# Dispatch transposes one step later, a layer norm inside the combination loop, and queries projected tokens-on-partitions

### Which function is being tuned?

```python
# soft mixture of experts (layer 0)
x = _layernorm(x, norm_g, norm_b)
se = _layernorm(slot_embeds, slot_g, slot_b) * scale
logits = jnp.einsum('bnd,esd->bnes', x, se)
dispatch = jax.nn.softmax(logits, axis=1)
combine = jax.nn.softmax(logits.reshape(x.shape[0], x.shape[1], -1), axis=-1)
slots = jnp.einsum('bnd,bnes->besd', x, dispatch)
gate = jax.nn.gelu(jnp.einsum('besd,edf->besf', slots, Wg) + bg[None, :, None, :], approximate=False)
up = jnp.einsum('besd,edf->besf', slots, Wu) + bu[None, :, None, :]
eout = jnp.einsum('besf,efo->beso', gate * up, Wd) + bd[None, :, None, :]
return jnp.einsum('bns,bso->bno', combine, eout.reshape(eout.shape[0], -1, eout.shape[-1]))

x = _layernorm(x + _L0_ffn_ref(x, ...), axis=-1)

# second attention (layer 1), 16 heads of 8
q = x @ Wq + bq
kv = (x @ Wkv_down + bkv_down) @ Wkv_up + bkv_up
q, k = apply_rope(q), apply_rope(k)
...
```

### What does the change do?

Dispatch: the exponentials' buffer has three tiles instead of two, and transposes and products follow three and four steps behind the logits. Combination: the first batch goes slot block by slot block over four tiles at once, in four PSUM banks (two taken over from the experts), and the other batches may run three tiles ahead of the sums. The norm of batches 0 to 2 (statistics, root, scaling) and its transposes are issued inside this loop, and that of batch 3 behind it; the phase `norm_rows` after it is gone, and the load of the attention's bias table moves into `prepare1`. Preparation: queries come from four matmuls per batch with the tokens as the stationary operand, straight to tokens on partitions; their bias is a broadcast tile, added by VectorE where it copied before, and the projection with features on partitions, ScalarE's bias and the four transposes are gone.

```diff
@@ -751,10 +751,10 @@
 def dispatch0(nc, xn, xnT, seT, LT, slotsT, mx, ident, gain, shift, loads):
 
 
-    L_T, L_M = 2, 3
+    L_T, L_M = 3, 4
     PER = 2 * ST
     with Phase(nc, "d0") as ph:
-        DI = ph.sb("dispatch", [P, 2, T])
+        DI = ph.sb("dispatch", [P, 3, T])
         DT = ph.sb("dispatchT", [P, 2, NB, P])
         nmax, sums, rsum = (ph.sb(n, [P, 2, 1]) for n in ("nmax", "sums", "rsum"))
         s_vm, s_ta = ph.sem("slot_maxima"), ph.sem("copied_a")
@@ -776,7 +776,7 @@
             wait(nc.tensor, s_n, i * PER + u + 1)
             copied(nc.tensor, i * PER + u - 1)
             for n in range(NB):
-                last = nc.tensor.transpose(TB[u % 2][:, n, :], DI[:, u % 2, n * P:(n + 1) * P], ident[:, :])
+                last = nc.tensor.transpose(TB[u % 2][:, n, :], DI[:, (i * PER + u) % 3, n * P:(n + 1) * P], ident[:, :])
             last.then_inc(s_T, 1)
 
         def mix(i, u):
@@ -834,8 +834,8 @@
         def exps(i, u):
             wait(nc.scalar, s_mx, i * PER + u + 1)
             wait(nc.scalar, s_r, i * PER + u - 1)
-            wait(nc.scalar, s_T, i * PER + u - 1)
-            nc.scalar.activation(DI[:, u % 2, :], LG[u % 2][:, :], ACT.Exp, bias=nmax[:, u % 2, :],
+            wait(nc.scalar, s_T, i * PER + u - 2)
+            nc.scalar.activation(DI[:, (i * PER + u) % 3, :], LG[u % 2][:, :], ACT.Exp, bias=nmax[:, u % 2, :],
                                  accum_out=sums[:, u % 2, :]).then_inc(s_e, 1)
 
         def keep(i, u):
@@ -851,7 +851,8 @@
 
         def normalise(i, u):
             wait(nc.gpsimd, s_r, i * PER + u + 1)
-            nc.gpsimd.tensor_tensor(DI[:, u % 2, :], DI[:, u % 2, :], rsum[:, u % 2, :].broadcast_to([P, T]),
+            d = DI[:, (i * PER + u) % 3, :]
+            nc.gpsimd.tensor_tensor(d, d, rsum[:, u % 2, :].broadcast_to([P, T]),
                                     ALU.mult).then_inc(s_n, 1)
 
         with nc.Block() as block:
...
@@ -908,10 +909,16 @@
         EO = [ph.ps(f"out{k}", [P, B // 2, D]) for k in range(2)]
         Y = [ph.ps(f"y{k}", [P, T]) for k in range(2)]
         MT, LOW = Y
+        Y += [u[:, :, :].rearrange("p k c -> p (k c)") for u in U]
         s_g, s_h, s_m, s_d, s_o = (ph.sem(n) for n in ("gated", "gelu", "times", "down", "out_"))
         s_mt, s_nm, s_sp, s_low, s_sub, s_ex = (ph.sem(n) for n in (
             "maxima_turned", "maxima", "maxima_spread", "maxima_kept", "lowered", "exped"))
         s_xn, s_one, s_y, s_rc, s_ad = (ph.sem(n) for n in ("x_normed", "ones_in", "mixed", "recip", "added"))
+        s_std, s_rstd, s_off, s_nv, s_na, s_xt = (ph.sem(n) for n in (
+            "roots", "rstd_", "off_", "normed_v_", "normed_a_", "x_turned"))
+        s_xc = ph.sem("x_copied")
+        XT = [g[:, :, :].rearrange("p k c -> p (k c)") for g in G]
+        PARTS = (slice(0, 3 * NB), slice(3 * NB, NT))
 
         def gate_up(n):
             wait(nc.tensor, s_w[n % R], (n // R + 1) * 48)
@@ -949,18 +956,66 @@
                                         start=True, stop=True)
             last.then_inc(s_sp, 1)
 
+        def mix_first(pe):
+
+            wait(pe, s_o, E0)
+            wait(pe, s_one, 1)
+            wait(pe, s_low, B)
+            for k in range(ST):
+                wait(pe, s_ex, k + 1)
+                for u in range(NB):
+                    last = nc.tensor.matmul(Y[u][:, 0:D + 1], LT[:, k, u * P:(u + 1) * P], eout[:, k, 0, :],
+                                            start=(k == 0), stop=(k == ST - 1))
+                    if k == ST - 1:
+                        last.then_inc(s_y, 1)
+
         def mix(t):
             b, u = divmod(t, NB)
-            if t == 0:
-                wait(nc.tensor, s_o, E0)
-                wait(nc.tensor, s_one, 1)
-                wait(nc.tensor, s_low, B)
             wait(nc.tensor, s_ex, (b + 1) * ST)
-            wait(nc.tensor, s_ad, t - 1)
+            wait(nc.tensor, s_ad, t - 3)
             for k in range(ST):
-                last = nc.tensor.matmul(Y[t % 2][:, 0:D + 1], LT[:, b * ST + k, u * P:(u + 1) * P], eout[:, k, b, :],
+                last = nc.tensor.matmul(Y[t % 4][:, 0:D + 1], LT[:, b * ST + k, u * P:(u + 1) * P], eout[:, k, b, :],
                                         start=(k == 0), stop=(k == ST - 1))
             last.then_inc(s_y, 1)
+
+
+        def turn_x(b):
+            wait(nc.tensor, s_nv, b + 1)
+            wait(nc.tensor, s_na, b + 1)
+            if b == 0:
+                wait(nc.tensor, s_m, E0)
+            wait(nc.tensor, s_xc, b - 1)
+            for n in range(NB):
+                last = nc.tensor.transpose(XT[b % 2][:, n * P:(n + 1) * P], x_nat[:, b * NB + n, :], ident[:, :])
+            last.then_inc(s_xt, 1)
+
+        def root(i):
+            norm.sems["mean_var"].wait(nc.scalar, PARTS[i].stop)
+            nc.scalar.activation(norm.std[:, PARTS[i]], norm.mv[:, PARTS[i], 1], ACT.Sqrt, bias=epsc[:, 0:1]).then_inc(s_std, 1)
+
+        def invert(i):
+            wait(nc.vector, s_std, i + 1)
+            nc.vector.reciprocal(norm.rstd[:, PARTS[i]], norm.std[:, PARTS[i]]).then_inc(s_rstd, 1)
+            wait(nc.vector, s_rstd, i + 1)
+            nc.vector.scalar_tensor_tensor(out=norm.off[:, PARTS[i]], in0=norm.mv[:, PARTS[i], 0], scalar=-1.0,
+                                           in1=norm.rstd[:, PARTS[i]], op0=ALU.mult, op1=ALU.mult).then_inc(s_off, 1)
+
+        def normed_v(b):
+            for t in (b * NB, b * NB + 1):
+                last = nc.vector.tensor_scalar(x_nat[:, t, :], x_nat[:, t, :], norm.mv[:, t, 0:1], norm.rstd[:, t:t + 1],
+                                               ALU.subtract, ALU.mult)
+            last.then_inc(s_nv, 1)
+
+        def normed_a(b):
+            wait(nc.scalar, s_off, 1 + b // 3)
+            for t in (b * NB + 2, b * NB + 3):
+                last = nc.scalar.activation(x_nat[:, t, :], x_nat[:, t, :], ACT.Identity, bias=norm.off[:, t:t + 1],
+                                            scale=norm.rstd[:, t:t + 1])
+            last.then_inc(s_na, 1)
+
+        def x_turned_out(b):
+            wait(nc.scalar, s_xt, b + 1)
+            nc.scalar.activation(turned[:, b * T:(b + 1) * T], XT[b % 2][:, :], ACT.Copy).then_inc(s_xc, 1)
 
 
         def gelu(n):
@@ -1015,10 +1070,10 @@
             wait(nc.vector, s_y, t + 1)
             if t == 0:
                 wait(nc.vector, s_xn, NT)
-            nc.vector.reciprocal(rsum[:, t % 4, :], Y[t % 2][:, D:D + 1]).then_inc(s_rc, 1)
+            nc.vector.reciprocal(rsum[:, t % 4, :], Y[t % 4][:, D:D + 1]).then_inc(s_rc, 1)
             wait(nc.vector, s_rc, t + 1)
             x = x_nat[:, t, :]
-            nc.vector.scalar_tensor_tensor(out=x, in0=Y[t % 2][:, 0:D], scalar=rsum[:, t % 4, :], in1=x,
+            nc.vector.scalar_tensor_tensor(out=x, in0=Y[t % 4][:, 0:D], scalar=rsum[:, t % 4, :], in1=x,
                                            op0=ALU.mult, op1=ALU.add).then_inc(s_ad, 1)
 
         def state(t):
@@ -1045,8 +1100,12 @@
                         spread_max(n - 1)
                     if n:
                         down(n - 1)
-                for t in range(NT):
+                mix_first(pe)
+                for t in range(NB, NT):
                     mix(t)
+                    if t > 3 * NB:
+                        turn_x(t - 3 * NB - 1)
+                turn_x(B - 1)
 
             @block.scalar
             def _(a):
@@ -1056,6 +1115,16 @@
                         keep_max(n - 1)
                 for j in range(NE):
                     exps(j)
+                nc.scalar.activation(norm.warm[:, :], epsc[:, 0:1], ACT.Sqrt)
+                root(0)
+                for b in range(B - 1):
+                    normed_a(b)
+                    if b:
+                        x_turned_out(b - 1)
+                x_turned_out(B - 2)
+                root(1)
+                normed_a(B - 1)
+                x_turned_out(B - 1)
 
             @block.gpsimd
             def _(g):
@@ -1084,13 +1153,24 @@
                         add(t)
                     if t:
                         state(t - 1)
+                    if t == 3 * NB:
+                        norm.aggregate(nc.vector, 3 * NB)
+                        invert(0)
+                        for b in range(B - 1):
+                            normed_v(b)
+                norm.aggregate(nc.vector, NT)
+                invert(1)
+                normed_v(B - 1)
+    norm.stated = norm.aggregated = 0
+    for n in ("stats", "mean_var"):
+        norm.sems[n].done(NT)
 
 
 
 RS = 4 * HD1
 
 
-def prepare1(nc, xT, ident, qsT, ksT, vN, inf, bias, ones, wq, wd, wu, bu, cos, sin, s_w):
+def prepare1(nc, xT, ident, qsT, ksT, vN, inf, bias, ones, wq, bq, wd, wu, bu, cos, sin, s_w, loads):
 
 
 
...
@@ -1110,11 +1190,11 @@
         rs = ph.sb("rs", W4)
         prod = ph.sb("prod", W4)
         score, gate, gate2 = (ph.sb(n, [P, NB, H1]) for n in ("score", "gate", "gate2"))
-        PQ, PN, PC = ph.ps("pq", [P, T]), ph.ps("pn", [P, T]), ph.ps("pc", [P, T])
```

(31 more changed lines are left out.)

### What did one profiled run look like?

One profiled execution on the slowest core, in us unless ns is written; L12 is line 12 of the kernel. 1 busy time (PEld: TensorE's weight loads), 2 busy tenths in 40 slices (PEclk: granted clock), 3 DMA queues, 4 the chain that ended last, 5 costly groups with the idle time before them and its releaser, 6 DMA issues. The chain is left out here.

```text
span 900.5 us, 24425 instructions
## 1 busy us (share of the span) xinstructions
PE 777.3 (86%) x10098; PEld 527.5 (59%) x10098; DVE 567.6 (63%) x1317; ACT 434.1 (48%) x848; POOL 182.1 (20%) x207
## 2 busy tenths in 40 slices
PE   6889999995589989987797999999999962899975
PEld 5668888874456668777365333433434432577755
DVE  4576676665366656974466878888888738333323
ACT  1534434342457653282356266666666642344431
POOL 1000000000034453000333000000000002577750
PEclk9899999998799999999889599999999985799998
DMA  8100000000030003302000000000000106111115
GB/s 211 22 3 4 4 3 5 3 4 3 18 101 1 1 1 97 115 1 59 13 1 7 1 4 3 3 3 3 3 3 3 37 1 195 47 49 47 49 33 140
DMA packets 40378, 29.22 MB, mean 32 GB/s; under 512 B 11146, under 2 KB 38642, under 8 KB 40046
## 3 DMA queue, kind: packets, MB, share of 16 engines
q1 hardware_dynamic: 34178, 21.37, 8.8%
q0 software_dynamic: 2496, 4.66, 2.0%
q10 hardware_dynamic: 3596, 1.63, 0.7%
HBM read 23.19 MB, written 4.65 MB: 31 GB/s over the span
## 5 line engine op out<-in xcount | busy, mean ns | idle before, releaser
L1506 DVE TENSOR_REDUCE a_negmax<-a_rowscores 128x1 f32<-128x512 f32 x256 | 163.3, 683 | 19.1 <-PE a_rowscores L1412 11.6
L1595 ACT ACTIVATE a_probs<-a_scoresT 128x1024 f32<-128x1024 f32 x128 | 131.1, 1025 | 81.1 <-PE a_scoresT L1432 81.0
L453 PE MATMUL a_proj<-xT,w_qkv 128*64 128x128 f32 x1536 | 105.5, 283 | 9.1 <-DVE a_q L552 6.1
L453 PEld LDWEIGHTS a_proj<-xT,w_qkv 128*64 128x64 f32 x1536 | 84.4, 139 | 19.4 <-DVE a_q L552 6.6
L1412 PE MATMUL a_rowscores<-ksT,qsT 24*128 24x512 f32 x256 | 81.2, 533 | 3.7 <-DVE a_negmax L1506 1.1
L1432 PE MATMUL a_scoresT<-bias,fold 96*32 96x512 bf16 x1024 | 80.9, 394 | 0.0
L1449 PE MATMUL a_outT<-a_probs,a_vz 128*32 128x256 f32 (+1 forms) x896 | 75.3, 414 | 0.3 <-ACT a_probs L1595 0.3
L1423 PE MATMUL a_scoresT<-qsT,ksT 26*128 26x512 f32 x256 | 65.7, 508 | 0.0
L585 ACT ACTIVATE a_v<-a_proj,bqkv 128x128 f32<-128x128 f32 x128 | 36.6, 372 | 50.3 <-PE a_proj L453 50.3
L604 POOL TENSOR_TENSOR a_probs<-a_probs,a_rsum 128x512 f32<-128x512 f32 x16 | 16.4, 1048 | 182.1 <-DVE a_rsum L532 182.1
L1423 PEld LDWEIGHTS a_scoresT<-qsT,ksT 26*128 26x128 f32 x256 | 24.2, 186 | 45.4 <-issue 42.3
(11 more groups left out here) (323 smaller groups left out, 1569.5 us busy)
## 6 DMA issues: line engine op xcount, KB each, us to landing
wg<-in_L_ffn_Wg_dram SPq DMA_DIRECT2D x16, 128.0 KB, 2.1
wu<-in_L_ffn_Wu_dram SPq DMA_DIRECT2D x16, 128.0 KB, 2.3
wd<-in_L_ffn_Wd_dram SPq DMA_DIRECT2D x16, 128.0 KB, 2.3
w_qkv<-in_L_attn_w_qkv_dram SPq DMA_DIRECT2D x12, 128.0 KB, 4.4
bias<-in_att_bias_dram SPq DMA_DIRECT2D x1, 1536.0 KB, 8.8
e_wgu<-in_L_ffn_w_gate_dram SPq DMA_DIRECT2D x8, 176.0 KB, 3.1
e_wgu<-in_L_ffn_w_up_dram SPq DMA_DIRECT2D x8, 176.0 KB, 3.1
x_nat<-in_L_attn_x_dram SPq DMA_DIRECT2D x4, 256.0 KB, 4.0
```

The costliest lines, as they stand in the source:

```text
L453: last = nc.tensor.matmul(PJ[f % 2][rows[half], j, :], w[:, c, k // 3 * 4 + j, :], xT[:, t0:t0 + P], start=True, stop=True)
L1506: nc.vector.tensor_reduce(neg[:, n % 2, w // 2, h:h + 1], slot("max", i)[:, :], AX.X, ALU.max, negate=True).then_inc(release("max", i), 1)
L1595: nc.scalar.activation(PR[:, J % 3, 2 * p:2 * p + 2, :], S2[U % 2][:, :, :], ACT.Exp).then_inc(s_e, 1)
```

### How fast was the old version?

| what | value |
|---|---|
| median of 3 runs | 903.35 us |
| profiled execution, its own time / span | 902.29 / 900.5 us |
| TensorE busy, share of the span | 777.3 us, 86% |
| VectorE / ScalarE / GpSimd busy | 567.6 / 434.1 / 182.1 us |
| dispatch, exponentials | 247.0 to 327 us |
| dispatch, 290 to 320 us: TensorE / VectorE / ScalarE busy | 27.72 / 20.60 / 20.85 of 30 us, granted clock 1.00 |
| combination, 400 to 420 us: TensorE busy | 20.00 of 20 us, clock 1.00 |
| norm, 420 to 427 us: TensorE busy | 2.02 of 7 us, clock 0.81 |
| 427 to 434 us: TensorE busy | 5.52 of 7 us, clock 0.50 |
| preparation, 445 to 480 us: TensorE / VectorE / ScalarE busy | 27.52 / 23.85 / 23.20 of 35 us, clock 0.90 |

### What happened to the run time?

New time over old: 0.9856, so faster.

The kernel took 889.1 us (median of 4 runs, 887.4 to 893.6) against 903.34 us before: a ratio of 0.9856, 95% interval 0.9836 to 0.9877, or 14.2 us less. The prediction was 892 us. The profiled execution is the slowest of the four, 893.6 us with a span of 891.8 us, so its stages add up to a gain of 8.7 us and not to the 14.2 us of the medians; the other 5.5 us are seen in no trace.

A forecast was written before the change was run, and what follows sets the result against it. The prediction took TensorE, or a chain through it, to set the pace in each of the three stages touched. Its terms, 4 + 2.2 + 1.4 + 3.7 = 11.3 us of gain, gave 892 us, range 886.5 to 897.5.

The forecast's parts named there:

- Dispatch: Dispatch stage: a third buffer and one more step of lag remove TensorE's 7.9 us wait for GpSimd's tile; 4 us gain.
- Combination: Start of the combination: slot block by slot block, the first matmul starts with the first exponentials; 2.2 us gain.
- Norm: Behind the last combination tile: 10.3 us shrink to 5.4 us, with turns and a 1.3 us stall moved ahead; 1.4 us net.
- Preparation: Query projection: 5.2 us and transposes of 2.7 us go, matmuls of 4.2 us come; 3.7 us gain counted in all.
- the hope for the clock: First projections of the preparation: their clock of 0.50 may not fall so far, as TensorE idles less; no separate size.
- The rival in which stalls inside the combination outweigh the norm's gain: Combination stalls delay the last tiles beyond the norm's saving, and PSUM holds dispatch; about 906 us; chance of slower 0.03.

### Why was the prediction right, and where two of its terms were wrong?

The main cause of the 14.2 us is time in which TensorE stood idle and now doesn't: in the profiled pair, 123.2 us before and 112.8 us after, 10.4 us less over the whole span. Four waits went or shrank: for GpSimd's scaled tile in dispatch, for the exponentials ahead of the combination, for the norm behind it, and for the biased queries in the preparation. TensorE's busy time rose by 1.7 us all the same, since much of the preparation ran at half clock, and the pair differs by 8.7 us; the profiled execution is the slowest of its kernel.

Each part was put back alone: with the norm as a phase of its own the kernel took 8.7 us more, with dispatch as before 5.8 us, with the old query path 3.9 us, with the first combination batch tile by tile 2.6 us. The first two are clear of the scatter: their ratios to the kernel before have 95% intervals of 0.9918 to 0.9956 and 0.9900 to 0.9939, against 0.9836 to 0.9877 for the kernel after. Those of the other two (0.9859 to 0.9925 and 0.9843 to 0.9933) overlap with it, and for them the lengths of the stages carry the argument. The four add to 21.0 us and not to 14.2 us. Whether they depend on each other, or the medians of a few executions are off by a few us each, isn't shown: the times of one variant lie 3 to 7.5 us apart.

**Dispatch: right in mechanism, somewhat too small.** The prediction said that a third buffer and a step more of lag remove TensorE's 7.9 us wait for GpSimd's scaled tile, and that the longer drain and the loop through two PSUM banks take half of it back: 4 us. The wait is gone entirely. A new wait of 3.8 us for ScalarE's copy of the turned tile came in its place, the one for its copy of the logits grew from 1.3 to 1.8 us, and the time from the last logits to the first expert grew from 8.2 to 8.9 us. The stage went from 87.0 to 81.7 us, 5.2 us less, of which 3.4 us are less idle time of TensorE and 1.9 us less busy time (77.0 to 75.1 us); no trace shows why the same instructions were busy for less. The clock isn't the reason: with dispatch put back the stage took 86.6 us at the same mean clock of 0.97, and the kernel 5.8 us more.

**Combination: right.** The prediction said that slot block by slot block the first matmul no longer waits for all eight exponentials, 2.2 us. The distance from the first expert went from 57.5 to 55.3 us, 2.2 us less. With the first batch tile by tile again it was 57.5 us, and the last sum came 2.2 us later than in two kernels with the slot-block order whose clock was low there as well; the kernel took 2.6 us more.

**Norm: the step that was mis-sized most.** The prediction took 10.3 us from the last combination tile to the last copy before and 5.4 us after, and set 3.3 us for three turns and 1.3 us for a stall against it. These terms leave 10.3 - 5.4 - 3.3 - 1.3 = 0.3 us, not the 1.4 us that went into the sum; with 0.3 us the sum is 10.2 us and the time 893 us, in the same range. Against the measurement the terms were too pessimistic in three ways. The time to the last copy is 4.3 us instead of 5.4 us; in the old tail stood ScalarE's table load of 1.28 us (at 421.50 us), which now runs inside the combination (at 400.72 us). The turns were priced at 1.1 us, the length of a turn in the phase before, where the clock was at 0.55 to 0.50; in the loop, at full clock, a turn is 0.60 us long and moves the next tile by 0.43 us. And only two turns stand ahead of the last tile: the third, at 415.80 us, runs behind it. Turns and the stall of 1.04 us together made the combination 2.1 us longer (29.4 us with the norm behind it, 31.5 us with the norm inside, both at full clock), where 4.6 us had been set. So the move is worth 5.9 - 2.1 = 3.8 us by the stages. The two kernels in which TensorE was kept busy by spare transposes, one with the norm in the loop (886.7 us) and one with the norm behind it (890.2 us), differ by 3.4 us.

Without the spare transposes the same move is worth 8.7 us (897.8 against 889.1 us), and the transposes alone take 7.6 us off the kernel with the norm behind the combination; the ranges of these two don't overlap. There TensorE idles 4.66 us and comes back at 0.50, and with the transposes the clock stays at 1.00 in that stretch. So some of the gain follows the clock, and the prediction had left that out of the norm's term. How much isn't settled: of the 6.3 us between the two profiled executions only 2.4 us lie in the tail and the preparation, and the rest in stages that the transposes don't touch. The Trainium skill, "TensorE: Matmul & The Clock Gate", Part 1, puts it as "the default state is throttled, and activity releases the throttle"; these two traces agree, 0.50 behind the idle stretch without spare work and 1.00 with it.

**Preparation: right in size, and hidden in the profile after.** The prediction counted 3.7 us for 7.9 us of TensorE work gone and 4.2 us come, and said that the clock might not fall so far. In the profiled pair the stage became 0.8 us longer, 59.3 to 60.1 us. The old query path put back costs 3.9 us, and the traces point the same way: it took 59.5 us at a mean clock of 0.89, and 59.3 us at 0.91 in the kernel before, while the new path took 54.6 us at 0.88, in the kernel with the norm behind the combination. The profile after hides the saving behind the clock: TensorE worked from 420 to 440 us at 0.50, the mean of the stage was 0.81, and the new projections took 364 ns a product. Three traces in which the stage began at 1.00 have 288 ns, or 4.6 us in all, where 4.2 us had been predicted; with TensorE kept busy ahead of it the stage took 52.0 us. In place of the 4.8 us wait for the biased queries one for the latent's copy came, 3.0 us in the profile after and 0.7 to 4.9 us in the other traces of the new path. What failed here is the hope for the clock: the shorter idle stretch, 2.6 us and then 0.9 us, didn't prevent the fall in the profiled execution. Two other kernels had the same tail and the same preparation: with dispatch put back the clock was 0.68 from 420 to 424 us, 0.50 to 428 and 0.54 to 432, and the stage took 59.5 us; with the first combination batch tile by tile it began at 1.00 and took 54.2 us.

The sum was 11.3 us, the outcome 14.2 us, within the range. That the total came so near is luck in part: the norm's term didn't follow from its own figures, and these were off; dispatch gave 1.2 us more than its term; and one kernel's executions scatter (887.4 to 893.6 us) by as much as these misses. The rival in which stalls inside the combination outweigh the norm's gain didn't occur, since the last sum came only 1.0 us later behind the first combination matmul.

**What stays open.** Why identical preparation code found the clock at 0.50 for 20 us in one execution and at 1.00 in another. The Trainium skill, "TensorE: Matmul & The Clock Gate", Part 1, calls the start of full clock run-variable. The traces agree: over the same first combination tiles, with the same code ahead of them, the clock was 1.00 in the profiled execution after and 0.62 to 0.67 in three variants that differ only behind them. No trace here tells what decides it. Nor is it shown which stage holds the further 4 us of the slower executions of the kernel with the norm behind the combination; that their mean clock was lower (0.914 in four that took 897.7 to 900.2 us) fits the clock as the reason. Nor is it shown where the 5.5 us lie by which the medians gained more than the profiled pair.

### What carries over to other kernels?

Price an instruction that is moved by what it costs where it lands: a turn read behind an idle stretch, at half clock, was 1.09 us long and at full clock 0.60 us. Ask also which of the moved instructions stand ahead of the last one that counts: here two turns of three. A gap of TensorE costs itself and, in some executions, slower work behind it, so closing gaps between phases can be worth more than their length. Spare transposes in the gap are a cheap way to see whether the clock matters there (here they took 7.6 us off one kernel and 2.4 us, within the scatter, off the other), but compare the stages as well: part of such a difference can lie in stages that the transposes don't touch. Where a single profile shows a stage at another clock than its counterpart, undo the change alone, and compare medians and traces of like clock, before saying that the stage didn't gain.

### What did the runs show of the hardware?

Transposes alone kept the clock up. Between 414.2 and 424.2 us of the kernel with the norm behind the combination and TensorE kept busy, it ran nothing but float32 transposes, with gaps of at most 0.8 us, and the granted clock stood at 1.00. Without the 44 spare ones it had fallen to 0.50 by 420 us. The Trainium skill, "TensorE: Matmul & The Clock Gate", Part 4, says that transposes don't count as busy time for the clock in the same way; for these float32 transposes the measurement says otherwise, at least for holding a clock that is already full.

Low clock outlasted dense work. In the profiled execution after the change TensorE was busy 4.00 of every 4 us from 424 to 440 us, and the clock was 0.50 to 0.51 throughout; in the kernel before it was back at 1.00 by 436 us after a fall that began at about 424 us.
